# Four graph-attention layers on one core: the batch loop written out, sums of two rounds issued together, scores of layer 2 formed by difference

### What does this kernel compute?

```python
h = relu(layernorm(x)); x = x + L0(h, adj)
h = relu(layernorm(x)); x = x + L1(h, adj)   # 4 heads of 32
    s = leaky_relu(x[:, :, :, None, :] + x[:, :, None, :, :], 0.2)
    e = einsum('bhijk,hk->bhij', s, Wa)      # masked, softmax, times x
h = relu(layernorm(x)); x = x + L2(h, adj)   # 8 heads
    e = leaky_relu(s1[:, :, :, None] + s2[:, :, None, :] + a_b[None, :, None, None])
    att = softmax(where(adj > 0, e, NEG_INF)) # then the mean over heads
h = relu(layernorm(x)); x = x + L3(h, adj)   # the same scores, one head, elu
```

### What does the change do?

The loop is gone: all 18 periods are written out, and the waits count with constants. Two rounds of layer 1's sums stand at the place of the second. The matmuls of "lift" go round by round and not head by head. In layers 2 and 3 the node's own score comes into the bank by a matmul (the tile's slice of the score parts as weights, a column of picks broadcast over 512 columns as the moving data), and the ScalarE relu has no bias tile. In layer 2 the bank of head h - 2 is kept, and head h is added with the weights of head h - 2 taken off; the mask is added for heads 0 and 1 (and in layer 3) alone. Many places of the order and the shares of the relus are new numbers.

```diff
-LAG = 3
-LAG_BLOCK = 2.25
+PAIR = 2
+LAG = 2.97
+LAG_BLOCK = 1.84
...
-SHARE_HEAVY = 0.56
-SHARE_AFTER = 0.582
+SHARE_HEAVY = 0.547
+SHARE_AFTER = 0.601
...
-STEP0 = 25.41
-SCORE = 4.09
-RELU0 = 15.25
+STEP0 = 25.4
+SCORE = 3.27
+RELU0 = 13.83
...
-        def periods(engine, period):
-
-            period(-1, 1)
-            period(0, 0)
-            period(1, 1)
-            period(2, 0)
-            with engine.Fori(0, (BATCH - 4) // 2) as i:
-                period(2 * i + 3, 1)
-                period(2 * i + 4, 0)
-            period(BATCH - 1, 1)
-            period(BATCH, 0)
+        def periods(period):
+
+            for b in range(-1, BATCH + 1):
+                period(b, b % 2)
...
+                one_where_zero(pick[:, 2:H2, :], -H2 * part, [[-1, H2 - 2], [0, P]], -1.0).then_inc(const_step, 1)
...
-                    s.activation(ul[:, n % USLOTS, :], z_bank[n % 2][:, :], ACT.Relu, bias=ci[:, t, h:h + 1],
+                    s.activation(ul[:, n % USLOTS, :], z_bank[n % 2][:, :], ACT.Relu,
...
-                        v_.tensor_copy(sv[1][:, :, :], both[:, :, 0:H2])
-                        v_.tensor_tensor(ci[:, :, :], both[:, :, H2:2 * H2],
-                                         b2_row[:, None, :].broadcast_to([P, TILES, H2]),
+                        v_.tensor_tensor(sv[1][:, :, :, :].rearrange("p t g h -> p t (g h)"), both,
+                                         b2_row[:, None, :].broadcast_to([P, TILES, 2 * H2]),
                                          ALU.add).then_inc(value_free, 1)
...
-                        yield ADDS[r]
+                        if m % PAIR == 0:
+                            yield ADDS[r + PAIR - 1]
...
-                    mm(z_bank[n % 2][:, :], pick[:, h, :], parts_l[:, :], True, False)
-                    mm(z_bank[n % 2][:, :], ident_b[:, :], mask_l[:, t, :], False, True).then_inc(z_ready, 1)
+
+                    z = z_bank[n % 2][:, :]
+                    if h < 2:
+                        mm(z, ident_b[:, :], mask_l[:, t, :], True, False)
+                    mm(z, pick[:, h, :], parts_l[:, :], False, False)
+                    mm(z, parts_l[:, tile(t)], pick_c[:, h, :].broadcast_to([P, NODES]), False, True).then_inc(z_ready, 1)
```

More of the change, by code:

```diff
@@ L49 @@
 RING = 6 * H1 * NODES
-LAG = 3
-LAG_BLOCK = 2.25
+PAIR = 2
+LAG = 2.97
+LAG_BLOCK = 1.84
 LAST = 164
-HEAVY_FIRST = 24
+HEAVY_FIRST = 23.93
 HEAVY_LAST = 126
@@ L112 @@
         if not batches:
-            at = max(at, ADDS[before] + 0.3)
+            at = max(at, ADDS[before // PAIR * PAIR + PAIR - 1] + 0.3)
     RELUS.append(at)
@@ L125 @@
             HEADS[-1].append(h)
[L128 to L133, removed]
+TO_TAKE = 2.03
+TO_MIRROR = 2.07
+TO_MASKED = 3.15
+ROW_STEP = 1.89
+TO_EXP = 1.97
+TO_TURN = 1.49
 TO_COPY = 1.05
-TO_ATTEND = 2.17
-TO_JOIN = 2.65
+TO_ATTEND = 1.45
+TO_JOIN = 2.67
 TAKE = [ADDS[ROUNDS * q + ROUNDS - 1] + TO_TAKE for q in range(GROUPS)]
@@ L147 @@
 JOIN = [at + TO_JOIN for at in ATTEND]
-NORM0 = 0.05
+NORM0 = 0.273
 TURN0 = NORM0 + 9.0
-FIRST0 = 17.49
-STEP0 = 25.41
-SCORE = 4.09
-RELU0 = 15.25
[L156 to L161, removed]
+FIRST0 = 17.64
+STEP0 = 25.4
+SCORE = 3.27
+RELU0 = 13.83
+MAX0 = 16.7
+EXP0 = 17.33
+PT0 = 19.94
+PTC0 = 20.29
+ATT0 = 22.09
+ADD0 = 24.2
 TILE0 = [FIRST0 + STEP0 * t for t in range(TILES)]
 MASKS0 = [4.0 + 1.5 * n for n in range(KINDS)]
-MASK1 = 8.5
+MASK1 = 4.83
 NORM1 = TILE0[-1] + ADD0 + 2.0
 TURN1 = NORM1 + 9.0
-STEP1 = 2.94
+STEP1 = 2.93
 Y4 = [TURN1 + STEP1 * (h + 1) + 0.5 for h in range(H1)]
@@ L196 @@
 ITEM = [PARTS2 + 3.0 + STEP2 * n for n in range(ITEMS2)]
-RELU2 = 1.16
-MAX2 = 3.09
+RELU2 = 1.33
+MAX2 = 3.33
 EXP2 = 4.41
@@ L209 @@
 PARTS3 = clear(PROJ3 + 3.0, VALUE_HELD, 1.3)
-STEP3 = 1.46
+STEP3 = 1.51
 ITEM += [PARTS3 + 2.5 + STEP3 * t for t in range(TILES)]
-RELU3 = 1.2
-MAX3 = 1.39
-EXP3 = 4.94
+RELU3 = 1.27
+MAX3 = 2.96
+EXP3 = 5.02
 for t in range(TILES):
@@ L266, in use_before @@
             continue
-        if not isinstance(batch, int) or 0 <= batch + later < BATCH:
+        if 0 <= batch + later < BATCH:
             return which, later
@@ L272, in since @@
 def since(engine, semaphore, value):
-    if not isinstance(value, int) or value > 0:
+    if value > 0:
         engine.wait_ge(semaphore, value)
@@ L340, in build @@
         pick = sb("pick", [P, H2, P], BF16)
+        pick_c = sb("pick_c", [P, H2, 1], BF16)
         pick1 = sb("pick1", [P, H1, GROUP], BF16)
@@ L353, in build @@
         v2 = sb("v2", [DIM, 2 * H2])
-        b2_row = sb("b2_row", [P, H2])
+        b2_row = sb("b2_row", [P, 2 * H2])
         w3_sb = sb("w3_sb", [DIM, DIM])
@@ L397, in build @@
         pl_t = sb("pl_t", [P, TILES, P])
-        sv = [sb("sve", [P, TILES, H1]), sb("svl", [P, TILES, H2])]
-        sr = [sb("sre", [P, TILES, H1]), sb("srl", [P, TILES, H2])]
-        s_b = [sb(f"s_b{c}", [P, TILES, P], BF16) for c in "el"]
+        sv = [sb("sve", [P, TILES, 1, H1]), sb("svl", [P, TILES, 2, H2])]
+        sr = [sb("sre", [P, TILES, 1, H1]), sb("srl", [P, TILES, 2, H2])]
+        s_b = [sb(f"s_b{c}", [P, TILES, PER_TILE, GROUP], BF16) for c in "el"]
         parts_1 = pair("parts_1", [P, NODES], BF16)
         parts_l = sb("parts_l", [P, NODES], BF16)
-        ci = sb("ci", [P, TILES, H2])
         hw = sb("hw", [P, TILES, VALS])
@@ L454, in bank_free @@
                 engine.wait_ge(semaphore, uses.upto(k + later, which[1]))
-        def periods(engine, period):
-            period(-1, 1)
-            period(0, 0)
-            period(1, 1)
-            period(2, 0)
-            with engine.Fori(0, (BATCH - 4) // 2) as i:
-                period(2 * i + 3, 1)
-                period(2 * i + 4, 0)
-            period(BATCH - 1, 1)
-            period(BATCH, 0)
+        def periods(period):
+            for b in range(-1, BATCH + 1):
+                period(b, b % 2)
         def has(b, later):
-            return not isinstance(b, int) or 0 <= b + later < BATCH
+            return 0 <= b + later < BATCH
         @block.sync
@@ L502, in _ @@
             sp.dma_start(aw_sb, a_w).then_inc(w_in, 16)
-            sp.dma_start(b2_row[:, :], a_b.rearrange("(o h) -> o h", o=1).broadcast_to([P, H2])).then_inc(w_in, 16)
+            sp.dma_start(b2_row[:, H2:2 * H2], a_b.rearrange("(o h) -> o h", o=1).broadcast_to([P, H2])).then_inc(w_in, 16)
             sp.dma_start(a12[:, 0:1], a1.rearrange("(d o) -> d o", o=1)).then_inc(w_in, 16)
@@ L522, in period @@
                     hand_mask(b - 1, 1 - odd)
-            periods(sp, period)
+            periods(period)
             store(BATCH - 1)
@@ L535, in _ @@
             for t in (ident[:, :], ident_b[:, :], far_b[:, :], spread[:, :, :, :], pick[:, :, :],
-                      pick1[:, :, :], s_b[0][:, :, :], s_b[1][:, :, :]):
+                      pick1[:, :, :], s_b[0][:, :, :, :], s_b[1][:, :, :, :], pick_c[:, :, :]):
                 g.memset(t, 0.0).then_inc(const_step, 1)
             g.memset(half[:, :], -0.5).then_inc(const_made, 1)
-            pool.wait_ge(const_step, 8)
+            pool.wait_ge(const_step, 9)
             def one_where_zero(t, base, pattern, fill=1.0):
@@ L549, in _ @@
                 if part:
-                    pool.wait_ge(const_step, 8 + 2 * part)
+                    pool.wait_ge(const_step, 9 + 5 * part)
+                one_where_zero(pick1[:, :, :], -H1 * part, [[-1, H1], [0, GROUP]]).then_inc(const_step, 1)
                 one_where_zero(pick[:, :, :], -H2 * part, [[-1, H2], [0, P]]).then_inc(const_step, 1)
-                one_where_zero(pick1[:, :, :], -H1 * part, [[-1, H1], [0, GROUP]]).then_inc(const_step, 1)
-            pool.wait_ge(const_step, 14)
+                one_where_zero(pick_c[:, :, :], -GROUP - H2 * part, [[-1, H2], [0, 1]]).then_inc(const_step, 1)
+                pool.wait_ge(const_step, 9 + 5 * part + 3)
+                one_where_zero(pick[:, 2:H2, :], -H2 * part, [[-1, H2 - 2], [0, P]], -1.0).then_inc(const_step, 1)
+                one_where_zero(pick_c[:, 2:H2, :], -GROUP - H2 * part, [[-1, H2 - 2], [0, 1]],
+                               -1.0).then_inc(const_step, 1)
+            pool.wait_ge(const_step, 9 + 5 * 3)
             g.memset(x_out[:, 0, 0:1], 1.0).then_inc(const_made, 1)
@@ L559, in power, with split @@
                                 ALU.pow).then_inc(rstd_ready[which], 1)
-            def split(which, count, heads, high, middle, low):
+            def split(which, count, heads, kinds):
+                wide = H2 if which else H1
+                high, middle, low = [s_b[which][:, :, 0:kinds, wide * part:wide * part + heads] for part in range(3)]
                 def own(n, ins):
@@ L566, in own @@
                         pool.sem_inc(pool_passed, 1)
-                v, r = sv[which][:, :, 0:heads], sr[which][:, :, 0:heads]
+                v, r = sv[which][:, :, :, 0:heads], sr[which][:, :, :, 0:heads]
                 own(1, g.tensor_copy(high, v))
@@ L584, in early_split @@
                 pool.sem_inc(pool_passed, 1)
```

(38 more changed lines are left out.)

### What does the profiler show before the change?

One profiled execution on the slowest core, in us unless ns is written; L12 is line 12 of the kernel. 1 busy time (PEld: TensorE's weight loads), 2 busy tenths in 40 slices (PEclk: granted clock), 3 DMA queues, 4 the chain that ended last, 5 costly groups with the idle time before them and its releaser, 6 DMA issues. The chain is left out here.

```text
span 3368.4 us, 95783 instructions
## 1 busy us (share of the span) xinstructions
PE 2814.0 (84%) x33037; PEld 1260.4 (37%) x33037; DVE 2823.6 (84%) x8995; ACT 2832.7 (84%) x6066; POOL 139.5 (4%) x329
## 2 busy tenths in 40 slices
PE   4698888888888888888898888888888888889775
PEld 1234343433424343343434334343343434334242
DVE  2488989898897988979898898988979798897866
ACT  0488989899797988979899797988979799898966
POOL 1000000000000000000000000000000000000000
PEclk9999999999999999999999999999999999999986
DMA  0000000000000000000000000000000000000000
GB/s 18 16 23 2 17 12 1 24 5 18 11 17 13 1 18 11 17 12 12 17 2 17 12 17 12 1 18 12 17 12 14 16 2 18 11 2 12 1 11 4
DMA packets 30558, 40.17 MB, mean 12 GB/s; under 512 B 3048, under 2 KB 19824, under 8 KB 30064
## 3 DMA queue, kind: packets, MB, share of 16 engines
q1 hardware_dynamic: 30064, 33.78, 3.1%
HBM read 21.19 MB, written 4.19 MB: 8 GB/s over the span
## 5 line engine op out<-in xcount | busy, mean ns | idle before, releaser
L1063 PE MATMUL bank<-relu_s,slot_w 128*32 128x512 f32 (+3 forms) x16384 | 1278.7, 413 | 121.9 <-ACT relu_s L678 55.7
L678 ACT ACTIVATE relu_s<-y4b,y_biasb 128x512 f32<-128x512 f32 (+12 forms) x1480 | 751.4, 568 | 12.1 <-issue 12.1
L678 ACT ACTIVATE relu_s<-y4a,y_biasa 128x512 f32<-128x512 f32 (+12 forms) x1480 | 747.2, 565 | 0.0
L1063 PEld LDWEIGHTS bank<-relu_s,slot_w 128*32 128x32 f32 x16384 | 362.6, 110 | 767.0 <-issue 354.5
L912 DVE TENSOR_SCALAR relu_s<-y4a,y_biasa 128x512 f32<-128x512 f32 (+10 forms) x1848 | 586.4, 375 | 15.6 <-ACT y_biasa L653 15.6
L912 DVE TENSOR_SCALAR relu_s<-y4b,y_biasb 128x512 f32<-128x512 f32 (+10 forms) x1848 | 587.8, 375 | 12.9 <-issue 12.9
L816 DVE CUSTOM_DVE_ANT_0 ul<-ul,bank 128x512 f32<-128x512 f32 x576 | 391.1, 679 | 98.3 <-ACT ul L735 95.0
L735 ACT ACTIVATE ul<-bank,ci 128x512 f32<-128x512 f32 x576 | 398.5, 692 | 35.4 <-PE bank L1063 34.5
L744 ACT ACTIVATE ul<-ul,nmaxl 128x512 f32<-128x512 f32 x512 | 374.4, 731 | 12.1 <-DVE nmaxl L816 11.7
L1012 DVE SCALAR_TENSOR_TENSOR acc<-ul,rinvl,acc 128x512 f32<-128x512 f32 x448 | 335.6, 749 | 12.2
L1063 PE MATMUL bank<-h_te,h_ak 128*128 128x512 f32 x512 | 297.0, 663 | 16.6 <-DVE score L867 7.9
(11 more groups left out here) (191 smaller groups left out, 3240.8 us busy)
## 6 DMA issues: line engine op xcount, KB each, us to landing
h_ak<-in_adj SPq DMA_DIRECT2D x16, 1024.0 KB, 5.3
x_in<-in_x SPq DMA_DIRECT2D x16, 256.0 KB, 2.8
mask_l<-mask_1a SPq DMA_DIRECT2D x8, 512.0 KB, 3.7
out<-x_out SPq DMA_DIRECT2D x16, 256.0 KB, 2.4
mask_l<-mask_1b SPq DMA_DIRECT2D x8, 512.0 KB, 3.0
wa_quad<-in_L_gnn_Wa SPq DMA_DIRECT2D x16, 0.1 KB
w_sb<-in_L_gnn_W SPq DMA_DIRECT2D x3, 64.0 KB
ak_row<-in_L_gnn_a SPq DMA_DIRECT2D x4, 0.5 KB
```

The costliest lines, as they stand in the source:

```text
L678: s.activation(relu_at(r, h), y4[odd][:, h, GROUP * q:NODES], ACT.Relu, bias=y_bias[odd][:, h, r:r + 1]).then_inc(relu_act, 1)
L1063: return T.matmul(o, l, r, start=start, stop=stop, skip_group_check=True)
```

### How long did it take before?

| what | value |
|---|---|
| median of 3 runs | 3375.98 us (3374.14 to 3377.72) |
| the profiled execution | 3370.5 us, span 3368.4 us |
| PE busy | 2814.0 us, 84% of the span |
| PEld (weight loads) busy | 1260.4 us, 37% |
| DVE busy | 2823.6 us, 84% |
| ACT busy | 2832.7 us, 84% |
| mean granted TensorE clock | 0.951 |

### What was expected?

No engine was taken to bound the kernel alone; TensorE, VectorE and ScalarE follow one fixed order. 3376 us less 42 (loop) and 16 (new places) gave 3318 us, with TensorE even on scores and pairs; range 3265 to 3372.

### What happened to the run time?

Run time went down by 2.7%.

The changed kernel takes 3282.6 us (3276.35 to 3288.36, 4 runs) against 3375.1 us before: 92 us less, ratio 0.9727 with a 95% interval of 0.9706 to 0.9747.

The account below looks back on a forecast made before the run.

Parts of the forecast that it names:

- the loop: Looped periods: 201.1 us each against 197.6 us in straight code; writing them out saves 3.5 us in 12 periods, 42 us.
- new places: Order of work in each period: the changed places save 1 us a period, 16 us in all.
- the scores: Layers' scores by difference: a third matmul for 12 of 36 items costs TensorE 4.7 us a period.
- the pairs: Layer 1's sums, two rounds at one place: 0.05 us saved on each of 128 rounds, 6.4 us a batch on TensorE.
- waits on registers: Looped code: the part of the 3.5 us a period beyond the jump back, taken as waits on counts held in registers.
- One reading behind this term: ScalarE's busy time: 174.7 and 174.9 us in 193 us before the loop's work, 168.4 to 170.2 us inside it.
- VectorE's two small instructions: Each layer's front: scores by difference remove instructions of 0.18 and 0.15 us, which was called little.
- The strongest way to the other side: Whole run: 3.5 us belong to the schedule, TensorE's 4.7 us a period stay on the path; 75 us more, 3450 us; slower 0.10.

### Why was the prediction right, and where its terms were not?

Forecast was 3318 us, 58 us less than before, in a range of 3265 to 3372; measured were 3282.6 us, 92 us less. The side and the range were right. The main cause was the one forecast: the loop. The kernel before with its loop written out and nothing else took 3326.6 us, 47 of the 92 us. The other 44 us came another way than forecast, and that the sum stayed in the range is in part luck. The forecast had 16 us for new places and, on balance, nothing for the scores and the pairs. Taken one after the other on the straight code, the scores by difference bring 35 us (3291.7), the new places another 39 (3252.2), and the pairs of rounds take 30 back (3282.6): two gains set too low and a loss set at nothing.

- **The loop costs 3.5 us in each of its 12 periods, 42 us in all, a part of it at the jump back and the rest in waits on registers.** The size was right: 47 us measured. Periods of the kernel before, from store to store, took 203.3 us on average where they begin with a jump back (five of them) and 198.8 us in the second half of a pass; in the straight code they took 196.9 us. At the five jumps VectorE stood 2.5 to 2.7 us and ScalarE 2.2 to 2.8 us with no releaser in the profile. TensorE stood 3.7 to 4.1 us, but at the same place of the loop's first period, where there is no jump, it stood 3.66 us for VectorE. That first period took 202.1 us without a jump, so the jumps are worth some 6 to 13 us of the 47, and the larger part lies elsewhere in the looped code. Whether that is waits on registers stays open. The Trainium skill, in "Runtime: NRT & Kernel Launch", section "Instruction fetch mechanics", says that a taken branch out of the prefetched window stalls until its target is fetched. The stands at the five jumps fit that, and none stands where the loop is entered; no row here shows the fetch itself. One reading behind this term was wrong: of the two stretches in which ScalarE's 174.7 and 174.9 us were taken as work ahead of the loop, the second (665 to 858 us) lies inside it, since the first looped period began at 671.4 us. The straight code, too, does less in the two later stretches (173.3 and 172.0 us), so not all of the fall to 168.4 and 170.2 us was the loop's.

- **The scores by difference cost TensorE 4.7 us a period and save little.** Wrong: a gain was left out. The TensorE side is about right: the three groups of these matmuls are busy 226.6 + 225.3 + 76.1 = 528.0 us after and 232.5 + 229.1 = 461.6 us before, 4.2 us a graph. But the forecast priced only VectorE's two small instructions and passed over ScalarE. Without a bias tile the relu out of a bank takes 597 ns, not 692, which is 54 us of ScalarE over 576 of them. A tile of zeros put back as the bias of these relus, with nothing else changed, made the kernel 3305.4 us, 23 us slower. By what stands beside them, the scores are worth 35 to 63 us; beside the pairs and the new places it is 46 us, of which the bias tile is the 23. Whatever the added matmuls cost is less than that. The Trainium skill, in "ScalarE: Activation LUTs", section "What ACT_TABLE_LOAD costs", gives about 93 ns for each pointer operand of an activation; the relus agree, at 95 to 98 ns. The trace before held the hint: there, from 1200 to 2000 us, relus of the same size from a bank without a bias tile (into h_tl) took 597 ns. In the same part of the change, "lift" done round by round makes its small matmuls (1024 records) busy 11.9 us in all where they were 30.2; that was not timed alone.

- **A pair of rounds saves TensorE 0.05 us a round, so TensorE comes out even.** The busy time was right in kind: the sums are busy 1195.1 us in pairs and 1281.2 us singly, all else as changed, 86.1 / 2048 = 0.04 us a round. (The forecast also took a round for four records; the 16384 records of 16 x 128 rounds make it eight, so a round of width 512 costs 17.8 / 16 = 1.11 us, not 0.56.) The step from there to the time failed. With the pairs alone taken out, the changed kernel took 3252.2 us, 30 us less. Pairs cost 13 us (new places, old scores) to 80 us (old places, old scores). With everything else as changed, TensorE's wait in front of layer 0's scores was 70.6 us with pairs and 32.9 us without. At the old places that wait hardly moved (20.0 us for 16.1); there TensorE's transposes of e waited longer for ScalarE (103.8 us for 65.0) and ScalarE's relus of layers 2 and 3 for TensorE (60.8 us for 27.9). Less busy time on TensorE, in an order that three engines follow together, came with more waits; what share of the cost each wait has was not tried.

- **New places, 16 us.** Too low in three cases of four: beside the new scores they bring 39 us with single rounds and 73 us with pairs, beside the old scores 12 us and 78 us. They help the pairs most, and not enough.

- **The strongest way to the other side: the 3.5 us are the schedule's and not the loop's, and the added matmuls stay on the path for 75 us more.** Neither came: with the loop alone written out 47 us went, and with the new scores alone the straight code went from 3326.6 to 3291.7 us.

What is left open: what the loop costs beyond its jumps, and what the loop would cost beside the other parts of the change, which was not run; what of the scores' gain beyond the bias tile is "lift", the front, or the order; and how much of the pairs' cost is TensorE's clock, whose granted mean at the old places was 0.924 with pairs and 0.958 without.

### What carries over to other kernels?

A loop costs more than its jumps: compare whole periods inside it with periods of the same work in straight code. Here that difference (201.1 against 197.6 us in each of 12 periods) gave a forecast of 42 us where 47 us were measured, while the stands at the jumps show only a part of it. Before an engine's stand is put down to a jump, look at what the engine does at the same place where there is none. Look at what an engine reads, not only at how many instructions it issues: a per-partition bias that is added by a matmul instead took 95 ns off each ScalarE relu of 128x512 here. Do not price a regrouping by the busy time that it spares on one engine when three engines are each busy 84% of the span: what filled a gap before may be gone from it.

### What did the runs show of the hardware that was not expected?

- A bias tile costs a ScalarE relu of 128x512 out of a bank 95 to 98 ns (597 ns without it in the changed kernel, 695 with it put back, 692 in the kernel before), also when it holds only zeros.
- The small matmuls of "lift" (32 weight columns) overlap more when neighbours in the order write different quarters of the partitions: with the head as the outer loop they were busy 30.2 us for 1024 records, with it as the inner loop 11.9 us, at the same mean of 173 to 174 ns for one.
- At the five jumps back of a loop of two periods VectorE stood 2.46 to 2.73 us and ScalarE 2.16 to 2.79 us on "issue". TensorE stood 3.69 to 4.08 us, but 3.66 us without a jump, then for VectorE.
- Of the looped code's periods the six in the second half of a pass, which begin without a jump, took 198.8 us on average, those of the straight code 196.9 us.
